# One opening table, bias rows spread by transposes, and bias additions on VectorE in a four-layer graph network

**Profiler page.** The page is one execution under the profiler, slowest core; times in us unless marked ns, Lnnn a source line. Parts: engine busy times, 40 slices in busy tenths (PEclk is TensorE's granted clock), DMA queues, the critical chain, the costliest instruction groups (busy, mean ns, idle before and its releaser), DMA issues. The chain is left out here.

```text
span 215.0 us, 5646 instructions; the slowest of 8 cores (211.9 to 215.0 us)
## 1 busy us (share of the span) xinstructions
PE 193.0 (90%) x1744; PEld 171.2 (80%) x1744; DVE 152.6 (71%) x621; ACT 157.2 (73%) x550; POOL 74.7 (35%) x74
## 2 busy tenths in 40 slices
PE   2999998979989999899999999998999879797863
PEld 0788895969879899599987989997999768685741
DVE  0324539976898786989749996998579975665661
ACT  2015448647789999987899975777869999999360
POOL 0004557896625043205418510855113200220031
PEclk9999699999999999999999999999999999999995
DMA  3798800511060000052000301000010000010012
GB/s 112 183 243 273 165 19 2 124 52 49 3 122 2 3 2 5 2 108 66 2 3 2 101 0 43 11 3 0 0 52 2 5 0 3 2 49 4 0 49 98
DMA packets 10462, 10.52 MB, mean 49 GB/s; under 512 B 833, under 2 KB 9281, under 8 KB 10434
## 3 DMA queue, kind: packets, MB, share of 16 engines
q1 hardware_dynamic: 10434, 10.18, 18.4%
HBM read 8.08 MB, written 2.10 MB: 47 GB/s over the span
## 5 line engine op out<-in xcount | busy, mean ns | idle before, releaser
L737 ACT ACTIVATE te_sb<-te_sb,nmax 128x128 f32<-128x128 f32 x128 | 49.7, 396 | 1.9 <-DVE nmax L1025 1.9
L1025 DVE CUSTOM_DVE_ANT_0 te_sb<-ps,pair_bias_sb 128x128 f32<-128x128 f32 x128 | 28.7, 285 | 4.3 <-PE ps L555 4.0
L737 ACT ACTIVATION_READ_ACCUMULATOR te_sb<-te_sb,nmax 128x1 f32 x128 | 24.9, 195 | 0.0
L684 ACT ACTIVATE e_sb<-leaky_sb,nmax 128x128 f32<-128x128 f32 x48 | 18.9, 400 | 6.9 <-DVE nmax L914 4.6
L675 ACT ACTIVATE fp_sb<-ps 128x512 f32<-128x512 f32 x16 | 9.5, 591 | 17.0 <-DVE qk_sb L869 17.0
L859 DVE TENSOR_TENSOR xlo<-ps,xhi 128x512 fp32r<-128x512 f32 x24 | 16.4, 685 | 7.2 <-ACT xhi L667 7.2
L531 PE MATMUL ps<-fp_sb,pt_sb 128*128 128x256 f32 x64 | 18.7, 418 | 1.4 <-ACT pt_sb L694 0.9
L1157 POOL TENSOR_TENSOR xb_sb<-x,rows 128x512 f32<-128x512 f32 x8 | 10.4, 1304 | 26.8 <-DVE y L957 20.5
L566 PE MATMUL ps<-ident,te_sb 128*128 128x128 f32 x128 | 18.1, 275 | 1.4 <-ACT ptm_sb L717 0.9
L717 ACT ACTIVATE ptm_sb<-ps 128x512 f32<-128x512 f32 x32 | 17.9, 597 | 1.0 <-PE ps L566 0.7
L1152 POOL TENSOR_TENSOR x2b<-x,rows 128x512 f32<-128x512 f32 x8 | 10.4, 1303 | 21.4 <-DVE x L1065 19.7
(11 more groups left out here) (131 smaller groups left out, 574.5 us busy)
## 6 DMA issues: line engine op xcount, KB each, us to landing
xt<-in_x_turned SPq DMA_DIRECT2D x8, 256.0 KB, 4.8
x<-in_x SPq DMA_DIRECT2D x8, 256.0 KB, 5.4
out<-y SPq DMA_DIRECT2D x8, 256.0 KB, 2.5
adj<-in_adj SPq DMA_DIRECT2D x8, 128.0 KB, 3.6
rows<-in_rows SPq DMA_DIRECT2D x1, 512.0 KB, 10.1
w_2v<-in_W_v_and_gate SPq DMA_DIRECT2D x1, 258.0 KB, 9.6
w<-in_fc_w_t SPq DMA_DIRECT2D x1, 256.0 KB, 3.4
te_sb<-in_Wq_t SPq DMA_DIRECT2D x1, 256.0 KB, 7.5
```

Source lines behind the costliest of these rows:

```text
L684: last = act.activation(at(e[n], pair)[:, g, :], at(lk[n], pair)[:, g, :], ACT.Exp, bias=at(nmax[n], pair)[:, g:g + 1], accum_out=at(rsum[ ...
L737: last = act.activation(at(te2, pair)[:, j, c, g, :], at(te2, pair)[:, j, c, g, :], ACT.Exp, scale=-1.0, bias=at(nmax2, pair)[:, j, c, g:g ...
L1025: last = dve.tensor_tensor_reduce(at(te2, pair)[:, j, c, g, :], bank_of(f"sc{j}", pair)[:, (c * G + g) * P:(c * G + g + 1) * P], at(pair_b ...
```

**Old kernel.**

| what | value |
|---|---|
| time, median of 3 | 218.76 us |
| the profiled execution's own time, its span | 216.86 us, 215.0 us |
| TensorE busy (matmul) | 193.0 us, 90% |
| ScalarE busy | 157.2 us, 73% |
| VectorE busy | 152.6 us, 71% |
| GpSimd busy | 74.7 us, 35% |
| `w` (layer 0 weights, 256 KB): issue to landing | 3.4 us, issued at 0.73 us |
| `xt` (turned input, 256 KB each): issue to landing, median of 8 | 4.8 us, the first issued at 1.71 us |
| `columns` (12.5 KB), issue to landing | 3.9 us |
| `rows` (512 KB and 128 KB), issue to landing | 10.1 us and 7.3 us |

**Reference program.**

```python
# layer 0 (layer 3 has the same form)
f = x @ fc_w.T + fc_b
logits = (f @ q_w.T + q_b) + (f @ k_w.T + k_b).T
masked = logits + (1 - adj) * -1e9
x = softmax(leaky(masked, 0.01)) @ f + x
# layer 1
q = x @ Wq + bq; k = x @ Wk + bk
a = masked_softmax(q @ k.T / 16)
x = layernorm(x + a @ x @ Wc) * gamma + beta
# layer 2, 8 heads of 32
Q, K, V = x @ W_q + b_q, x @ W_k + b_k, x @ W_v + b_v
s = Q K.T / sqrt(32) + a_i + c_j + b_g + log(adj + 1e-9)
x = softmax(s) @ V + x
```

**Patch.**

- `ident`, `columns` and the scalars become one table, which is loaded first on the SyncE queue. The spread rows and the broadcast rows (640 KB written) are loaded no more. The first `xt` is issued from ScalarE's queue ahead of its table load.
- The logit rows and the five rows (`fc_b`, gamma, beta, `b_v`, `b_fc`) are made by transposing a broadcast column of the table against the identity (4 transposes of 128x128 each in place of the two products with ones, and 10 for the rows); ScalarE copies the five rows into SBUF.
- Ten products of a 128x128 tile of ones run on TensorE before anything else; nothing reads them.
- `p0:0` stands ahead of `cst` in TensorE's order. From the second pair on `p0` is one product of 258 columns instead of 256 and 2.
- The copies of the projections out of PSUM (`p0c`, `v2c`, `p3c`) move from ScalarE to VectorE, which adds the bias row in the same instruction; the three additions on GpSimd go, and the residuals read `x0`, `x2`, `x3` themselves.
- All five engine orders and the PSUM banks are laid out anew.

```diff
-            load_weight(wide["0"][:, :, 0:D], "fc_w0_t", s["weight0_loaded"])
-            sp.dma_start(spread[:], ins["spread"]).then_inc(s["spread_loaded"], 16)
-            load_xt(0)
-            sp.dma_start(columns[:], ins["columns"]).then_inc(s["columns_loaded"], 16)
-            sp.dma_start(ident[:], ins["ident"]).then_inc(s["ident_loaded"], 16)
+            sp.dma_start(table[:], ins["table"]).then_inc(s["table_loaded"], 16)
+            load_weight(wide["0"][:, :, 0:D], "fc_w0_t", s["weight0_loaded"])
             load_adj(0)
...
-            load_rows(0)
...
-            load_rows(1)
...
-                    pe.matmul(bank_of(f"sp{n}", pair), ones[:], spread[:, first:first + 2 * D], start=True, stop=True)\
-                      .then_inc(made[f"sp{n}"], 1)
+            def warm_up(pair):
+
+                pe.wait_ge(s["ones_done"], 1)
+                for _ in range(WARM):
+                    last = pe.matmul(bank_of("warm", pair)[:, 0:P], ones[:], ones[:], start=True, stop=True)
+                last.then_inc(drained["warm"], 1)
+
+            def spread_columns(name, first, end):
+
+                def emit(pair):
+                    pe.wait_ge(s["table_loaded"], 16)
+                    take_bank(pe, name, pair)
+                    for i in range(first, end):
+                        for c in range(C):
+                            at_column = (i - first) * D + c * P
+                            last = pe.transpose(bank_of(name, pair)[:, at_column:at_column + P],
+                                                column[:, c, i:i + 1].broadcast_to([P, P]), ident)
+                    last.then_inc(made[name], 1)
+                return emit
...
-sp0:0 cst:0 p0:0 kb0:0 p0:1 pt0:0 kb0:1 cst1:0 pv0:0 comb:0 pt0:1 xt1:0 p0:2 tt1:0 xc1:0 s1:0 pv0:1 sp3:0 pt1:0
+warm:0 sp0:0 p0:0 cst:0 sr0:0 p0:1 kb0:0 cst1:0 kb0:1 sr1:0 pt0:0 comb:0 pv0:0 p0:2 xt1:0 pt0:1 sr2:0 sp3:0 kb0:2
...
+            act.dma_start(flat4(at(xt0, 0)), ins["x_turned"][0]).then_inc(xt_loaded[0], 16)
             act.preload_act_table_set("natural_log_exp_and_others")
...
-                    act.activation(at(dst, pair), banks_of(name, pair)[:, :, 0:D], ACT.Copy).then_inc(drained[name], 1)
...
+            def biased_projection(name, dst, buffer, index, row_done, columns_read, last_read):
+                def emit(pair):
+
+                    if pair == 0:
+                        dve.wait_ge(row_done, 1)
+                    ready(dve, columns_read, pair)
+                    ready(dve, made[name], pair)
+                    read_out(dve, last_read, pair, buffer)
+                    dve.tensor_tensor(at(dst, pair), banks_of(name, pair)[:, :, 0:D],
+                                      rows[:, index:index + 1, :].broadcast_to([P, G, D]), ALU.add)\
+                       .then_inc(drained[name], 1)
+                return emit
...
-                pool.tensor_tensor(at(xb[0], pair), at(x0, pair), both(FC_B0), ALU.add).then_inc(s["xb0"], 1)
...
-                pool.tensor_tensor(at(x2b, pair), at(x2, pair), both(BV2), ALU.add).then_inc(s["xb2"], 1)
...
-                pool.tensor_tensor(at(xb[3], pair), at(x3, pair), both(B_FC3), ALU.add).then_inc(s["xb3"], 1)
```

More of the change, by code:

```diff
@@ L33 @@
 FC_B0, GAMMA, BETA, BV2, B_FC3 = range(len(ROWS))
[L34 to L37, removed]
+ROW_PARTS = ((FC_B0, BETA), (BETA, B_FC3), (B_FC3, len(ROWS)))
+COLUMNS = (*ROWS, "L0_gnn_q_w", "L0_gnn_k_w", "L3_gnn_w_q", "L3_gnn_w_k",
+           "L1_gnn_bq", "L1_gnn_bk", "L2_gnn_b_q", "L2_gnn_b_k")
+Q_W0, K_W0, W_Q3, W_K3, BQ1, BK1, BQ2, BK2 = range(len(ROWS), len(COLUMNS))
 SCALARS = ("L0_gnn_q_b", "L0_gnn_k_b", "L3_gnn_b_q", "L3_gnn_b_k", "L2_gnn_b_g")
@@ new lines @@
+pv0:1 tt1:0 xc1:0 s1:0 p0:3 pt0:2 xt1:1 kb0:3 pt1:0 pv0:2 pv1:0 tt1:1 xc1:1 xt1:2 pt0:3 s1:1 p0:4 tt1:2 pt1:1 pv0:3
+xt2:0 pv1:1 xc1:2 qt2:0 xt1:3 s1:2 v2:0 kt2:0 cb2:0 xt2:1 pt1:2 sc:0 pv1:2 v2:1 xc1:3 pt2_1:0 tt1:3 cb2:1 qt2:1
+kt2:1 pt2_3:0 pt2_0:0 pt2_2:0 xt2:2 sc:1 pv2:0 s1:3 ot2:0 v2:2 xt3:0 qt2:2 cb2:2 kt2:2 p3:0 pt2_1:1 pt2_3:1 kb3:0
+pt2_2:1 pt2_0:1 sc:2 pt1:3 kb0:4 pv2:1 pv1:3 ot2:1 pt3:0 pt2_1:2 pv3:0 xt3:1 p0:5 pt2_0:2 p3:1 p0:6 pt0:4 pt2_3:2
+pt2_2:2 kb3:1 xt2:3 pv0:4 kb0:5 pv2:2 kt2:3 ot2:2 v2:3 qt2:3 pt0:5 xt1:4 cb2:3 xt3:2 sc:3 pt3:1 tt1:4 pv0:5 xc1:4
@@ new lines @@
+pv3:1 p3:2 s1:4 xt1:5 kb3:2 pt2_3:3 p0:7 pt1:4 pt2_2:3 pt2_1:3 pv1:4 pt2_0:3 pt3:2 xc1:5 kb0:6 pv2:3 tt1:5 ot2:3
+pv3:2 pt0:6 s1:5 xt3:3 pv0:6 kb0:7 xt2:4 p3:3 xt1:6 pt1:5 kb3:3 qt2:4 pv1:5 v2:4 pt3:3 kt2:4 cb2:4 tt1:6 sc:4 pt0:7
+xc1:6 s1:6 xt2:5 pv0:7 pv3:3 kt2:5 xt1:7 v2:5 qt2:5 cb2:5 pt2_2:4 pt2_3:4 pt2_1:4 pt1:6 sc:5 pt2_0:4 pv1:6 pv2:4
+tt1:7 ot2:4 xc1:7 s1:7 pt2_0:5 xt3:4 pt2_2:5 pt2_3:5 pt2_1:5 xt2:6 pt1:7 p3:4 pv1:7 kb3:4 qt2:6 v2:6 pv2:5 kt2:6
+ot2:5 pt3:4 cb2:6 xt2:7 sc:6 xt3:5 pv3:4 qt2:7 v2:7 p3:5 kt2:7 cb2:7 kb3:5 pt2_2:6 pt2_1:6 pt2_0:6 sc:7 pt2_3:6
@@ L81 @@
+pv2:6 pt2_1:7 pt3:5 ot2:6 pv3:5 pt2_0:7 pt2_3:7 pt2_2:7 xt3:6 pv2:7 ot2:7 p3:6 xt3:7 kb3:6 p3:7 kb3:7 pt3:6 pv3:6
+pt3:7 pv3:7
 """
 SCALAR_ORDER = """
[L84 to L87, removed]
@@ L114 @@
-x2:7 z3:4 bias2:6 max3:4 sc3:6 lo2:7 rinv2:5 sc1:6 rinv3:4 sc2:6 ac2:7 sc0:6 o2:5 bias2:7 x3:5 sc3:7 sc1:7 sc2:7
-sc0:7 rinv2:6 lo3:5 y:4 qk3:5 o2:6 z3:5 x3:6 max3:5 rinv2:7 lo3:6 o2:7 x3:7 qk3:6 z3:6 lo3:7 rinv3:5 max3:6 y:5
-qk3:7 z3:7 max3:7 rinv3:6 y:6 rinv3:7 y:7
+ones:0 cols0:0 consts:0 qk0:0 p0c:0 z0:0 max0:0 qk0:1 w0lo:0 cols1:0 z0:1 p0c:1 rinv0:0 clo:0 max0:1 x1:0 consts2:0
+qk0:2 mlo:0 p0c:2 lo1:0 rinv0:1 cols3:0 z0:2 max0:2 row1:0 x1:1 z1:0 max1:0 qk0:3 rinv1:0 z0:3 lo1:1 max0:3 p0c:3
@@ L125 @@
+lo0:7 neg0:6 full1:5 rstd1:4 neg0:7 full1:6 neg1:6 rstd1:5 full1:7 neg1:7 rstd1:6 rstd1:7
 """
 BANKS = {
-    "sp0": (2,),
+    "warm": (4,),
+    "sp0": (3,),
     "sp3": (2,),
+    "sr0": (7,),
+    "sr1": (3,),
+    "sr2": (4,),
     "cst": (0,),
-    "cst1": (2,),
-    "comb": (3,),
[30 rows of a table removed]
+    "cst1": (0,),
+    "comb": (0,),
[30 rows of a table added]
 }
 SEMAPHORES = (
-    "columns_loaded ident_loaded weight0_loaded spread_loaded rows0_loaded rows1_loaded wq1_loaded wk1_loaded context_loaded "
+    "table_loaded weight0_loaded wq1_loaded wk1_loaded context_loaded "
@@ L221, in build_program @@
         ps = ctx.enter_context(nc.psum_tensor("ps", [P, 8, 512], F32))
-        ident = sb("ident", [P, P])
-        ones = sb("ones", [1, P])
-        spread = sb("spread", [1, len(SPREAD) * D])
+        table = sb("table", [P, P + C * len(COLUMNS) + len(SCALARS)])
+        ident = table[:, 0:P]
+        column = table[:, P:P + C * len(COLUMNS)].rearrange("p (c n) -> p c n", c=C)
+        scalars = table[:, P + C * len(COLUMNS):]
+        ones = sb("ones", [P, P])
         wide = {n: sb(f"w_{n}", [P, C, DX]) for n in ("0", "1c", "2q", "2k", "2v", "3")}
@@ L229, in build_program @@
         rows = sb("rows", [P, len(ROWS), D])
-        columns = sb("columns", [P, C * len(COLUMNS) + len(SCALARS)])
-        column = columns[:, 0:C * len(COLUMNS)].rearrange("p (c n) -> p c n", c=C)
-        scalars = columns[:, C * len(COLUMNS):]
         qk_const = {n: sb(f"qk_const{n}", [P, G, 2]) for n in (0, 3)}
@@ L242, in ring @@
             return sb(name, [P, RINGS[buffer], *shape], dtype)
-        x0, x1, x2, x2b, x3, y = (ring(n, n, [G, D]) for n in ("x0", "x1", "x2", "x2b", "x3", "y"))
+        x0, x1, x2, x3, y = (ring(n, n, [G, D]) for n in ("x0", "x1", "x2", "x3", "y"))
         xt0, adj0 = ring("xt0", "xt0", [C, G, P]), ring("adj0", "adj0", [G, P])
@@ L251, in build_program @@
         fp = {n: ring(f"fp_sb{n}", f"fp{n}", [G, D]) for n in (0, 3)}
-        xb = {n: ring(f"xb_sb{n}", f"xb{n}", [G, D]) for n in (0, 3)}
         lk = {n: ring(f"leaky_sb{n}", "lk", [G, P]) for n in (0, 1, 3)}
@@ L324, in load_x @@
             def load_x(pair):
-                read_out(sp, s["xb0"], pair, "x0")
+                read_out(sp, drained["pv0"], pair, "x0")
                 sp.dma_start(at(x0, pair), graphs(x_dram, pair)).then_inc(x_loaded[pair % RINGS["x0"]], 16)
@@ L346, in load_weight @@
                 sp.dma_start(dst, ins[name].rearrange("(c p) n -> p c n", p=P)).then_inc(loaded, 16)
-            def load_rows(part):
-                first, end = ROW_PARTS[part]
-                sp.dma_start(flat(rows[:, first:end]), ins["rows"][:, first * D:end * D].broadcast_to([P, (end - first) * D]))                  .then_inc(s[f"rows{part}_loaded"], 16)
+            sp.dma_start(table[:], ins["table"]).then_inc(s["table_loaded"], 16)
             load_weight(wide["0"][:, :, 0:D], "fc_w0_t", s["weight0_loaded"])
-            sp.dma_start(spread[:], ins["spread"]).then_inc(s["spread_loaded"], 16)
-            load_xt(0)
-            sp.dma_start(columns[:], ins["columns"]).then_inc(s["columns_loaded"], 16)
-            sp.dma_start(ident[:], ins["ident"]).then_inc(s["ident_loaded"], 16)
             load_adj(0)
@@ L364, in _ @@
             load_adj(1)
+            load_weight(wide["1c"][:, :, 0:D], "L1_gnn_Wc", s["context_loaded"])
             load_xt(2)
```

(114 more changed lines are left out.)

123 lines of the change are left out of this document (50 added, 73 removed), and 66 rows, old and new, of tables (BANKS, PRODUCTS, RINGS).

**Forecast.** TensorE was taken to bound the kernel from its first projection, except ScalarE nearer its limit from 150 to 200 us. 218.8 less 2 us in the opening and 2 us late gave 214.8 us, range 210.5 to 218.6 us.

**Effect.** The edit saved 4.7% of the run time.

The kernel takes 209.22 us (median of 4 runs, 207.68 to 210.09) against 218.69 us before: ratio 0.9533, 95% interval 0.9451 to 0.9614. A second comparison gave 208.82 us against 217.07 us, ratio 0.9622 (0.9554 to 0.9689). So it is 8 to 10 us faster, where 4 were forecast.

The account below looks back on a forecast made before the run.

Parts of the forecast that it names:

- TensorE's rate in the opening: Opening: the ones products run while TensorE would wait for data and buy nothing; no term was given to its rate.
- the dip of the granted clock: Opening: the clock's fall to 0.66 for 20 to 25 us comes again, earlier, at the same price of some 1.7 us.
- The opening's other terms: Opening: projection 3.2 us sooner, joined two-column products about 1 us, ten transposes against that 2.2 us; net 2 us.
- the first projection would start earlier: Opening: input issued at once and constants moved behind, so projection near 5.5 us instead of 8.69, 3.2 us sooner.
- The price of ten added transposes: Opening: transposes for the five rows cost about 0.22 us each, 2.2 us against the gain.
- The net: Opening: 2 us gained, carried through the TensorE-bound stretch.
- The late stage: From 150 to 200 us: ScalarE is nearer its limit than TensorE; relieving it gains 2 us, as TensorE soon becomes the limit.
- ScalarE's relief: ScalarE loses 9.5 and 5.2 us of copies; about a third, 5 us, lies between 150 and 200 us, counted as 2 us.
- VectorE's load: VectorE gains 24 additions near 687 ns each, 16.5 us; it has 15 us free between 150 and 200 us.
- The rival named in the prediction: Middle: VectorE's additions delay maxima or scores by 0.69 us each, eight pairs 5.5 us, giving 220.3 us; slower had chance 0.14.

**Why the prediction was right in direction and wrong in size.**

The kernel took 209.22 us, where 214.8 were forecast, with 2 us of gain in the opening and 2 us late. The measured gain of 8 to 10 us has two main parts, of nearly the same size. The ten products of ones bring TensorE to its high clock ahead of the first projection: without them alone the kernel took 212.79 us, 3.6 to 4.0 us more (4.9 to 6.9 us by the ratios to the kernel before). And the stretch from the last layer 0 sum to the last output became shorter, from 69.7 to 65.9 us on the slowest cores and from 68.7 to 63.6 us on two cores without a late dip of the clock, because less of TensorE's work was left by then.

**The step that failed: TensorE's rate in the opening.** The prediction held that ten products of ones buy nothing, because the dip of the granted clock at 20 to 25 us would come again, earlier and at the same price. It gave no term to the rate ahead of that dip, as if the opening ran at the high level. In fact the kernel before ran its opening at 1.2 GHz: eight products of 256 columns took 3.76 us, 470 ns each, and after the change 2.1 us, 263 ns each. With the ones alone taken out of the kernel after, its ratio to the kernel before went from 0.953 and 0.962 to 0.985, and the slowest core's first layer 0 sum slid from 18.9 to 26.0 us. The prediction had read the granted clock and not the duration of a product.

**The opening's other terms.** That the first projection would start earlier was right: 5.5 us forecast, 6.32 measured, against 8.69. The price of ten added transposes, 2.2 us at 0.22 us each, was taken too high: at the full rate the product behind a group of four starts 0.47 us after the group, 0.12 us for each, or an estimated 1.2 us for ten. The net, 2 us forecast, was 4.4 us at the first layer 0 sum of the slowest core. Without the ones there was no gain: the median core had that sum at 22.2 us, against 21.4 in the kernel before, and the slowest core at 26.0 against 23.3. The dip came back on five of eight cores in one trace, from 11 to 16 us on, and on none in the other; before, all eight had it. So "earlier" was right where it came, but it came on fewer cores.

**The late stage.** The forecast was 2 us from ScalarE's relief, all between 150 and 200 us. With 24 copies (15.1 us) put back on ScalarE under the new orders the kernel took 212.86 us instead of 208.82, so the relief is worth 4.0 us. But 2.8 of the 3.6 us seen between two cores with the same clock lay ahead of the last layer 0 sum, and the stretch from there to the last output took 64.5 us with the copies and 63.6 without. So the relief was taken at half its size and put in the wrong place, and of the 5 us gained at the end on cores with the same clock some 4 us have another source, which stays open. ScalarE's 46.39 of 50 us behind 150 us was taken for a limit there, while TensorE's idle time behind 150 us hardly changed (12.2 to 11.7 us); what changed was how much of its work was left by then. VectorE's load was forecast to rise by 16.5 us and rose by 10.3.

**The new orders.** The prediction gave them no term. The same moves under the old orders took 230.84 us, 6.8% more than the kernel before, and 233.4 us with the layer 3 copy placed later. The rival named in the prediction, that VectorE's additions hold up the maxima, is real there: VectorE waited up to 3.9 us for the buffer of such an addition while ScalarE waited up to 4.4 us for a maximum, and the loss of 14 us is larger than the rival's price of 5.5 us. Under the new orders, with other PSUM banks, those additions waited for TensorE 0.6 us in the whole run. How much of the gain the orders bring by themselves was not measured: the moved copies and the orders lean on each other, and no run had the new orders with the old copies.

**What stays open.** The ones on the kernel before gained nothing in the metric (1.006), as six cores lost the high clock again between 5 and 10 us and two never had it in time. Setting the constants ahead of the projection, as in the old opening, didn't bring that loss to the new kernel (208.77 us against 208.82). The one-partition product and the old loads were not tried by themselves. Nor was GpSimd's relief of 31 us.

**What to carry to other kernels.**

Check TensorE's clock by the duration of a product of known shape and not by the granted clock alone, above all ahead of the first change in that row: here it read 1.00 while products took 470 ns that took 236 later on. If the first real products run at half the rate of later ones, products on data that is there at once can fill the wait for the loads, as ten did here for some 4 us, but what follows them has to keep the clock: put on the kernel before, the same ten lost it again on six cores and gained nothing. Work moved between engines that run in a fixed order has to come with new orders and buffers: the same move cost 6.8% under the old ones and was part of a gain of 4 to 5% under new ones.

**What the runs showed of the hardware.**

- The granted clock read 1.00 in windows where TensorE's 128x256 records took 470 ns, and 1.00 where they took 236 ns (core 0 of the kernel before, from 8.94 and from 14.38 us). Its first clock record, at the high level, begins at 13.20 us.
- TensorE busy for 14.67 of 15 us stayed at 0.50 from 10 to 25 us (core 2, ones on the kernel before).
- Without the ones, cores that ran the same program on one chip reached the high level between 7.96 and 18.04 us, and their spans went from 205.3 to 210.7 us (204.7 to 211.0 us in another execution).
- A copy of 128x512 on ScalarE out of SBUF took 630 ns as a mean of 24, where copies out of PSUM took 591 ns in the kernel before.
- A sum of 128x512 on VectorE from SBUF took 817 ns before and 689 ns after the change, which took 31 us of work off GpSimd at the same time. Cause not tested.
